# Attention probabilities: six merging transfers a task in place of four, all sixteen tiles added by GpSimd

## The edit

Tiles 14 and 15 are no longer summed by TensorE but merged and added by GpSimd. There are six merges a task in place of four, in other pairs, and the first of them stands ahead of the first addition. The number of GpSimd additions stays nine. `total` comes at tile 5 of the next task in place of 2, the inversion and what follows it shift with it, and the projection comes at tile 12 in place of 11. As the last task sums tiles 10 to 15 on TensorE both before and after, only the places of its merges change.

```diff
-    TOTAL_AT, INVERT_AT, BACK_AT, OUT_AFTER, PROJECT_AT = 2, 3, 5, 3, 11
+    TOTAL_AT, INVERT_AT, BACK_AT, OUT_AFTER, PROJECT_AT = 5, 6, 8, 4, 12
...
     def by_pe(g):
-        return [14, 15] if g < TASKS - 1 else [10, 11, 12, 13, 14, 15]
+        return [] if g < TASKS - 1 else [10, 11, 12, 13, 14, 15]
...
     def merged(g):
-        return [(2, 3), (5, 6), (8, 9), (11, 12)][:4 if g < TASKS - 1 else 3]
+        return [(2, 3), (4, 5), (7, 8), (9, 10), (12, 13), (14, 15)] if g < TASKS - 1 else [(2, 3), (5, 6), (8, 9)]

     def merge_after(g):

-        return {1: 0, 3: 1, 4: 2, 6: 3} if g < TASKS - 1 else {1: 0, 3: 1, 4: 2}
+        return {0: 0, 1: 1, 3: 2, 4: 3, 6: 4, 7: 5} if g < TASKS - 1 else {0: 0, 3: 1, 4: 2}

     def by_pool(g):
-        return [0, 1, 4, 2, 7, 5] + ([10, 8, 13, 11] if g < TASKS - 1 else [8])
+        return [0, 1, 2, 6, 4, 7, 11, 9, 12, 14] if g < TASKS - 1 else [0, 1, 4, 2, 7, 5, 8]
...
                 def total(g):

                     pe.wait_ge(sem("pool_added"), NADD * g + len(by_pool(g)) - 1)
+                    if g and not by_pe(g):
+                        pe.wait_ge(sem("projected_added"), units_before[g])
                     for j in range(QB):
                         mm = pe.matmul(sum_bank[DH * j:DH * j + DH, :], ones[:, :],
-                                       prob_sum[:, g % 2, j * 512:j * 512 + 512], start=False, stop=True)
+                                       prob_sum[:, g % 2, j * 512:j * 512 + 512], start=not by_pe(g), stop=True)
...
-                    if kt == by_pe(g)[0] and g:
+                    if kt == by_pe(g)[0]:
                         pe.wait_ge(sem("sum_read"), g)
-                        if g < TASKS - 1:
-                            pe.wait_ge(sem("projected_added"), units_before[g])
...
                             values(g - 1, KT - 1)
-                            sums(g - 1, KT - 1)
+                            if KT - 1 in by_pe(g - 1):
+                                sums(g - 1, KT - 1)
...
+                    if 0 in merge_after(g):
+                        merge(merge_after(g)[0])
                     for n in range(1, len(by_pool(g))):
```

## The program it belongs to

```python
attn = jnp.einsum('bhqd,bhkd->bhqk', q, k) * scale
attn = jax.nn.softmax(attn, axis=-1)
attn_out = jnp.einsum('bhqk,bhkd->bhqd', attn, v)
...
out = jnp.einsum('bnm,om->bno', xm, o_w[:m, :m]) + o_b[:m]
```

## Baseline

| what | value |
|---|---|
| time, median of 3 | 1593.38 us (1588.48 to 1593.46) |
| profiled execution: its time, its span | 1593.94 us, 1592.2 us |
| busy of the span: PE, DVE, ACT, POOL | 95%, 75%, 57%, 50% |
| granted TensorE clock, mean | 0.971 |
| attention stage | from about 774 us to the end |
| in 50 us of it (1130 to 1180): PE, DVE, ACT, POOL busy | 50.0, 40.6, 32.4, 42.8 us |
| one normalisation by GpSimd (L1697) | 1.29 us |
| one issue of a merge by GpSimd (L1712) | 0.89 us |
| merges issued in the task around 1150 us | 1111.14, 1124.23, 1129.95, 1141.36; then 1164.40 |
| loads of one task issued by SyncE | 1145.98 to about 1160 |
| busy share of the 16 DMA engines, 1147 to 1159 | 0.99 to 1.02 |
| the same, 1119 to 1123 | 0.01 |
| first scores of the next task | 1149.63 |

### Its profile

How to read it: one execution, slowest core, us unless ns; L and a number is a source line. 1 busy time by engine, 2 the same in 40 slices (tenths; PEclk the granted TensorE clock), 3 DMA queues, 4 the chain that set the end, 5 groups by cost and what they waited for, 6 DMA issues and landing times.

```text
span 1592.2 us, 33401 instructions
## 1 busy us (share of the span) xinstructions
PE 1517.6 (95%) x13192; PEld 1020.1 (64%) x13192; DVE 1200.2 (75%) x2797; ACT 900.5 (57%) x1778; POOL 804.0 (50%) x366
## 2 busy tenths in 40 slices
PE   5999999999999999985799999999999999999997
PEld 5788888888888888764455455555555555555443
DVE  4577787888888888777578877887887788868841
ACT  4555555555555554442566665666666666656675
POOL 4021110211111100002598789887987897887895
PEclk9999999999999999997799999999999999989999
DMA  6013335333223231253576585476664856757343
GB/s 134 19 33 85 85 85 125 98 85 105 76 71 80 76 88 55 81 143 98 146 157 141 137 191 125 95 187 156 135 150 108 191 130 147 169 120 172 87 104 76
DMA packets 96955, 180.99 MB, mean 114 GB/s; under 512 B 25132, under 2 KB 58976, under 8 KB 85600
## 3 DMA queue, kind: packets, MB, share of 16 engines
q1 hardware_dynamic: 84848, 105.81, 24.6%
q0 software_dynamic: 11568, 73.01, 22.5%
q10 hardware_dynamic: 384, 0.03, 0.0%
HBM read 68.73 MB, written 47.97 MB: 73 GB/s over the span
## 4 chain that ended last, share of the span: by engine, by line
PE 50%; POOL 0%; ACT 0%; DVE 0%; issue 0%; ACTq 0%; DVEq 0%
PE ab L1614 17%; PE ab L1551 15%; PE ab L1519 13%; PE ab L1579 2%; PE ab L1563 2%; PE ab L1533 1%; PE ab L1526 0%; POOL prob_sum L1722 0%; ACT probs L1679 0%; DVE wide L1758 0%; DVE inv_rows L1764 0%; DVE o_out L1802 0%; DVE res L1779 0%; ACT wide L1656 0%; DVE inv L1760 0%
## 5 line engine op out<-in xcount | busy, mean ns | idle before, releaser
L1679 ACT ACTIVATE probs<-ab 128x512 f32<-128x512 f32 x960 | 498.3, 604 | 288.2 <-PE ab L1614 281.3
L1742 DVE TENSOR_REDUCE part_max<-ab 128x1 f32<-128x512 f32 x888 | 550.6, 680 | 122.4 <-PE ab L1519 121.1
L1722 POOL TENSOR_TENSOR prob_sum<-prob_sum,probs 128x2048 f32<-128x2048 f32 x117 | 544.4, 4653 | 52.5 <-ACT probs L1679 31.8
L1614 PE MATMUL ab<-qs,ks 98*128 98x512 f32 x960 | 403.0, 428 | 6.8 <-PEq L318 4.8
L1519 PE MATMUL ab<-ks,qs 96*128 96x512 f32 x888 | 361.1, 407 | 0.0
L1614 PEld LDWEIGHTS ab<-qs,ks 98*128 98x128 f32 x960 | 182.5, 191 | 222.5 <-ACT probs L1679 111.1
L1551 PE MATMUL ab<-probs,vs 128*32 128x512 f32 x1920 | 257.4, 608 | 0.0
L328 POOL TENSOR_SCALAR resid<-h,res_scale,shift 128x256 f32<-128x256 f32 x64 | 35.1, 561 | 400.3 <-DVE shift L1007 377.8
L1519 PEld LDWEIGHTS ab<-ks,qs 96*128 96x128 f32 x888 | 170.7, 192 | 36.7 <-DVE part_max L1742 8.9
L138 POOL DMA_INDIRECT emb<-in_emb,index x64 | 61.4, 960 | 230.9 <-PE tb L497 214.9
L1040 DVE TENSOR_TENSOR attn_t<-four,mask 128x512 f32<-128x512 f32 x128 | 82.2, 684 | 20.5 <-PE four L569 18.9
(11 more groups left out here) (180 smaller groups left out, 2639.8 us busy)
## 6 DMA issues: line engine op xcount, KB each, us to landing
probs<-probs POOLq DMA_DIRECT2D x59, 1024.0 KB, 7.0
ks<-scr_hi SPq DMA_DIRECT2D x76, 256.0 KB, 5.8
scr_hi<-hi SPq DMA_DIRECT2D x52, 256.0 KB, 3.0
scr_lo<-lo SPq DMA_DIRECT2D x52, 256.0 KB, 3.1
ks<-scr_lo SPq DMA_DIRECT2D x38, 256.0 KB, 6.2
vs<-scr_v SPq DMA_DIRECT2D x35, 256.0 KB, 7.4
scr_v<-v SPq DMA_DIRECT2D x16, 512.0 KB, 4.0
qs<-scr_hi SPq DMA_DIRECT2D x120, 64.0 KB, 6.1
```

What stands on the lines that cost most here:

```text
L1614: pe.matmul(out[:, :], ks[slot[load_of[g][j]]][0:NEG, kt * P:kt * P + P], qs[g % 3][0:NEG, j * 512:j * 512 + 512], start=True, stop=True)\
L1679: act.activation(probs[:, kt % RING, j * 512:j * 512 + 512], src[:, :], ACT.Exp, scale=SCALE).then_inc(sem("unit_emptied"), 1)
L1722: pool.tensor_tensor(acc, other, probs[:, kt % RING, :], ALU.add)\
L1742: dve.tensor_reduce(part_max[:, r % 2, qt, j:j + 1], max_bank[units(g, i) % 3][:, :], AX.X, ALU.max)\
```

## Expected

GpSimd was to bound the kernel: TensorE's saving alone gave 1569 us, but late merges put the period near 56 us, 1.6 us over today's, 22 us over 14 tasks, about 1615 us. Predicted 1614 us, range 1568 to 1645.

## On the chip

Slower: a run takes 4.3% more time than it did.

The changed kernel takes 1660.24 us (median of four runs, 1651.61 to 1666.87) against 1590.93 us for the kernel before on the same chip: a ratio of 1.0433, 95% interval 1.0401 to 1.0465. It is slower by 69 us, on the side that was thought likelier, but outside the range.

The account below looks back on a forecast made before the run.

Parts of the forecast that it names:

- the side that was thought likelier: Whole kernel: slower by over 0.3%, chance 0.63, against 0.30 for faster and 0.07 for within 0.3%.
- TensorE saves about 1.76 us a task: Attention stage: two tiles' sums of about 0.88 us leave TensorE in each of 14 tasks, 24.6 us in all.
- GpSimd's own work, 50.7 us a task with merges that land in 7.0 us, fits: GpSimd's adds, normalisation, issues and short landing waits fit a 52.4 us period by under 2 us.
- The last two merges meet the burst and land late: Merges (12, 13) and (14, 15), issued about 47 and 53 us into a task, meet some 13 us of loads.
- They are late by an estimated 5 us a task: End of a task: two merges in the middle of the load burst cost 5 us more on the last one.
- the 1.4 us that I had counted as unavoidable: GpSimd adds reading a merge issued one add earlier: about 0.7 us of landing wait each, counted three times a task.
- a merge of 10.4 us that met only the tail of a burst: Kernel before: the merge issued at 1442.93 held its add until 1453.35, with 3.15 us of idle time.
- The period would be near 56 us, 1615 us in all: Attention tasks: GpSimd sets the period, 1.6 us more than today, 22 us over 14 tasks.
- ScalarE's ring of eight tiles would pass the lateness on to TensorE: Attention stage: the ring leaves GpSimd only about 3 us of lateness, so GpSimd then sets the period.
- The strongest way to the other side: Merges land within 9 us, GpSimd's lateness stays under 3 us, TensorE's saving stands: 1570 us; faster had chance 0.30.

## Review

### Why the direction was right and the size wrong

The main cause of the slowdown of 69 us is the last of the six merging transfers of a task. It is issued in the middle of the burst in which SyncE loads the keys, queries and values of a later task, and in the task shown takes 15.7 us to land in place of about 7. GpSimd can add its tile only then. The merge before it is late too, and the two waits together, 10.0 us, make GpSimd's loop 58.85 us a task, where TensorE took 54.19 before. With nearly all bytes of those loads left out the changed kernel took 1582.18 us, 78 us less, while the kernel before with the same cut stayed at a ratio of 0.9999. With the last merge alone left out, and the burst whole, it took 1602.38 us: the wait for the other merge stayed (4.56 us in one task), but by itself it nearly fits into GpSimd's spare time.

Point by point:

- **TensorE saves about 1.76 us a task.** Right: with small loads in both kernels the periods were 54.60 and 52.93 us, 1.67 us apart. In the changed kernel with its full loads none of that is seen, as GpSimd's loop is longer than TensorE's work.
- **GpSimd's own work, 50.7 us a task with merges that land in 7.0 us, fits.** Right: with small loads GpSimd kept a mean period of 52.93 us, and in one task (1107.91 to 1159.61) needed 51.0 us and waited 0.70 us for TensorE.
- **The last two merges meet the burst and land late.** Right as a mechanism.
- **They are late by an estimated 5 us a task.** This is the step that failed. The two waits for landings were 5.40 and 4.62 us in a typical task, 10.0 us together, against the 1.4 us that I had counted as unavoidable: 8.6 us more, not 5. That gives 59.3 us for GpSimd's loop with my own other terms, and 58.85 was measured. I had one row to go by, a merge of 10.4 us that met only the tail of a burst, and took little more than its 3 us for merges in the middle of one. The burst was also taken too short: in the kernel before, nine key loads with their queries and values kept the 16 engines full from about 1148 to 1165, 17 us and not 13. A better estimate adds up the work: 17 us for the burst and 5.3 us for each of the two merges (1 MB at the 199 GB/s of a merge alone) are 27.6 us. From the first key load at 1173.59 the end would be near 1201; the engines were full until about 1199, and the last merge was read at 1194.31. This sum was made after the fact and tested on no other case.
- **The period would be near 56 us, 1615 us in all.** It was 58.85 us over twelve tasks. Over the first 14 tasks the mean period was 58.24 us against 54.38 before, 54 us in all, of the 57.7 us between the two profiled spans; the three slower executions were not profiled. The upper end of the range, 1645, left only 3.7 us a task for a cost that I had read from one row.
- **ScalarE's ring of eight tiles would pass the lateness on to TensorE.** Only in part: TensorE stopped first at the reduction of the sums, 34.3 us in eleven waits, against 15.5 us for ScalarE. Which of the two it was made no difference: with that reduction two tiles later the first wait was gone, the second was 33.0 us and the kernel took 1668.28 us. How much lateness the ring itself allows, put at 3 us, was not measured.
- **The strongest way to the other side, merges that win against the short packets of the queries and land within 9 us.** It did not come about: the merges and the loads both lost, the keys landing in 9.7 us in place of 5.8.

The Trainium skill, page DMA: Bandwidth & Descriptors, section Queues, rings and completion order, says that each DMA engine takes its queues in turn, a packet at a time. The trace agrees in that both sides were slowed, a merge from 7.0 (median) to 15.7 us and the keys from 5.8 to 9.7 us (medians); how the engines divide their time was not measured.

What stays open: moving the loads gave back only 22 us (1638.44 us), as in some tasks keys still met the last merges and in others met the first. Whether another place for the loads would bring the 1582 us was not tried.

### What to carry to other kernels

When work moves from a busy engine onto a transfer, write down when in the period every transfer runs, before counting the engines' busy time: a mean DMA share of 0.63 (832 to 1542 in the kernel before) hid stretches of up to 17 us at 1.0. Where two streams meet in such a stretch, add up their work and ask when the awaited one can land at the latest; the delay of a transfer that only touches the tail is no measure of it. And leave room between issue and reader: a merge read one addition after its issue waits even for the 7 us of an undisturbed landing (1.41 and 1.09 us with small loads), while the merge issued at 1163.07, two additions ahead of its reader, waited for nothing. Whether two additions, 9.8 us, would be enough in the burst was not tried; the landings there took 11.7 and 15.7 us.

### What the runs showed of the hardware

- Merges and loads together moved 236 to 259 GB/s (the stretches from 1176 to 1196). In the kernel before, a merge alone kept the engines 0.96 busy at 199 GB/s (1131 to 1135), while loads without a merge moved 217 to 262 GB/s with the engines full (stretches of 2 us from 1149 to 1163), and 294 GB/s in another stretch of 4 us (1103 to 1107). I had not expected that a merge of 1 MB within SBUF costs the engines more time than 1 MB of loads.
- Two waits of TensorE cost more than their length, since the granted clock was at its lower level for some time behind them (0.77 in the stretch 1138 to 1142 of the changed kernel, 0.57 in the one from 1184 to 1188). Behind a wait of 3.17 us the reduction's eight matmuls took 1.90 us, against 1.07 us in the next task at the full clock; behind one of 1.96 us a values group took 1.75 us, against 1.06. The mean clock went from 0.971 to 0.955. How much of the slowdown this is was not separated.
- A wait can be listed under the wrong engine: in the changed kernel 7.98 us of idle time ahead of the last addition at 1135.51 stand under ScalarE, whose tile had been done since before the merge was issued at 1119.71; it was that merge's landing.
